# Three of the six choices of every token are gathered and added ahead of the last stage, by GpSimd

**Profile.** How to read it: one execution, slowest core, us unless ns; L and a number is a source line. 1 busy time by engine, 2 the same in 40 slices (tenths; PEclk the granted TensorE clock), 3 DMA queues, 4 the chain that set the end, 5 groups by cost and what they waited for, 6 DMA issues and landing times.

```text
span 1283.1 us, 24043 instructions
## 1 busy us (share of the span) xinstructions
PE 1153.5 (90%) x6894; PEld 1069.5 (83%) x6895; DVE 615.2 (48%) x1430; ACT 302.4 (24%) x562; POOL 525.4 (41%) x381
## 2 busy tenths in 40 slices
PE   4799887666997999999999999999999999998883
PEld 4788776556997999999999999999999999996772
DVE  4788888627332333333333333333333333357775
ACT  3333432232211222222122222222222222221110
POOL 3445765555004444144404404414444040037775
PEclk9889887868998999999999999999999999999996
DMA  6123535454166443344244234423442422247776
GB/s 247 50 101 115 197 141 199 175 212 165 33 225 224 163 149 98 130 144 141 82 149 149 78 137 148 149 82 141 147 143 82 149 74 79 77 134 247 245 239 192
DMA packets 74601, 187.09 MB, mean 146 GB/s; under 512 B 10448, under 2 KB 10448, under 8 KB 72000
## 3 DMA queue, kind: packets, MB, share of 16 engines
q1 hardware_dynamic: 53680, 103.80, 23.7%
q0 software_dynamic: 20880, 82.79, 18.8%
HBM read 115.51 MB, written 71.04 MB: 145 GB/s over the span
## 4 chain that ended last, share of the span: by engine, by line
PE 68%; issue 5%; POOL 5%; DVE 4%; DMA 4%; SPq 2%; ACT 1%; POOLq 0%; DVEq 0%; ACTq 0%
PE ps L656 36%; PE ps L677 19%; PE ps L646 4%; PE ps L666 3%; PE ps L619 3%; POOL raw L1642 2%; PE ps L608 1%; DMA tab<-y_dram,idx_now 1%; POOL x L1642 1%; DMA x<-y_dram,idx_now 1%; POOL sorted_dram L1520 1%; DMA sorted_dram<-tab 1%; DVE tail L991 1%; DVE acc L1279 1%; PE ps L569 1%
## 5 line engine op out<-in xcount | busy, mean ns | idle before, releaser
L656 PE MATMUL ps<-slots,tail 128*128 (+1 forms) x3360 | 580.4, 328 | 0.0
L656 PEld LDWEIGHTS ps<-slots,tail 128*128 128x128 f32 x3360 | 543.8, 191 | 0.0
L677 PE MATMUL ps<-slots,tail 128*128 (+1 forms) x1260 | 314.4, 394 | 10.5 <-DVE tail L991 10.2
L677 PEld LDWEIGHTS ps<-slots,tail 128*128 128x128 f32 x1260 | 233.6, 189 | 52.8 <-issue 6.9
L1580 POOL CAST slots<-raw 128x4352 fp32r<-128x4352 f32 x16 | 61.1, 3821 | 466.9 <-PE ps L677 376.5
L1256 DVE TENSOR_TENSOR arena<-arena,ps 128x352 f32<-128x352 f32 x140 | 72.7, 519 | 358.2 <-ACT arena L870 358.1
L807 ACT ACTIVATE tail<-ps 128x512 fp32r<-128x512 f32 (+2 forms) x296 | 151.3, 557 | 349.5 <-PE ps L646 320.0
L991 DVE TENSOR_TENSOR tail<-ps,tail 128x512 fp32r<-128x512 f32 (+2 forms) x296 | 178.3, 638 | 57.1 <-ACT tail L807 57.1
L870 ACT ACTIVATE arena<-ps 128x352 f32<-128x352 f32 x140 | 65.2, 466 | 458.7 <-PE ps L656 448.8
L1582 POOL TENSOR_TENSOR slots<-raw,slots 128x4352 fp32r<-128x4352 f32 x16 | 153.2, 9574 | 1.4
L1267 DVE COPY arena<-ps 128x512 f32<-128x512 f32 x108 | 74.7, 692 | 120.6 <-PE ps L677 120.6
(11 more groups left out here) (159 smaller groups left out, 746.3 us busy)
## 6 DMA issues: line engine op xcount, KB each, us to landing
arena<-sorted_dram SPq DMA_DIRECT2D x108, 256.0 KB, 2.6
y_dram<-arena SPq DMA_DIRECT2D x108, 256.0 KB, 2.1
raw<-w POOLq DMA_DIRECT2D x14, 1408.0 KB, 7.0
arena<-xn_dram SPq DMA_DIRECT2D x32, 256.0 KB, 3.7
raw<-w POOLq DMA_DIRECT2D x28, 256.0 KB, 7.5
sorted_dram<-tab SPq DMA_DIRECT2D x19, 256.0 KB, 2.0
acc<-x SPq DMA_DIRECT2D x8, 512.0 KB, 9.3
raw<-ctx_t SPq DMA_DIRECT2D x8, 512.0 KB, 3.3
```

What stands on the lines that cost most here:

```text
L656: mm = pe.matmul(bank, a[:, c, :], slots[:, bass.ds(off + at, INNER)], start=c == 0 and part == 0 and w == 0, stop=c == KC - 1 and part == 1)
L677: mm = pe.matmul(ps_y[j % 2], a[:, c, :], slots[:, bass.ds(off + at, D)], start=c == 0 and part == 0 and w == 0, stop=c == HC - 1 and part ...
```

**Starting point.**

| what | value |
|---|---|
| median of 3 runs | 1285.72 us (1279.93 to 1287.42) |
| the profiled execution | 1285.01 us, span 1283.1 us |
| PE, DVE, POOL busy | 90%, 48%, 41% of the span |
| L1279 DVE SCALAR_TENSOR_TENSOR (one gathered row tile added) | 749 ns each |
| L1642 POOL DMA_INDIRECT (one gather issued) | 1026 ns each, 0.3 us apart |
| casts of expert weights that follow the end of experts 10, 11, 12, 13 (L1580) | start at 894.80, 928.13, 981.39, 1028.06 us |
| last store to y_dram before the first gather | issued at 1136.01 us, 2.10 us to landing |

**Reference program.**

```
x = x + cross_attention(layernorm(x), W_qkv, W_o, ctx, keep 54)      # 2048 tokens, D = 512
h = layernorm(x)
scores = softmax(h @ gate_w.T)                                       # 16 experts
topk_w, topk_ids = top_k(scores, 6); topk_w /= topk_w.sum()
combine = einsum("tk,tke->te", topk_w, one_hot(topk_ids))
out = sum over e of combine[:, e] * swiglu(h, w13[e], w2[e])         # inner size 352
x = x + out + swiglu(h, sw13, sw2)                                   # shared part, inner size 704
```

**Change tried.** GpSimd gathers and adds choices 0, 1 and 2 of all tokens after experts 10, 11 and 12 are stored. For each of 16 tiles it issues one gather into a ring of four buffers, multiplies in place and adds to acc. The last stage gathers and adds choices 3, 4 and 5. The whole of y_dram is filled with zeros, in 14 transfers of 2 MB: one in each of the eight iterations of attention, six at the place where two were. SyncE issues them all.

```diff
-RING = 12
+EARLY = 3
+LATE = TOPK - EARLY
+LAST_CHOICE = EXPERTS - TOPK
+RING = UNROLL * LATE
+EARLY_RING = 4
...
+        ring_tail = ring[WSET // D:WSET // D + EARLY_RING]
...
+            def fill_y(part):
+                sp.dma_start(y_v[:, part * 8:part * 8 + 8, :], zeros.unsqueeze(1).broadcast_to([P, 8, D])).then_inc(y_filled, 16)
+
             def iteration(i):
                 if within(i - 2):
                     store_xn2(i - 2)
+                if within(i):
+                    fill_y(i)
                 if 1 <= i + 3 < BATCH if isinstance(i, int) else True:
                     sp.wait_ge(ct_split, i * 2 + 6)
                     load_ctx_t(i + 3)
@@ -455,6 +470,7 @@
                     rows = P if c < HC - 1 else rest
                     sp.dma_start(at[0:rows, c * D:(c + 1) * D], dn[c * P:c * P + rows, e, :]).then_inc(done, 16)
 
...
             for e in range(EXPERTS):
                 row = sp.value_load(pad_tab[0:1, e:e + 1], min_val=e * REGION, max_val=e * REGION + TOKENS)
                 sp.dma_start(sorted_dram[bass.ds(row, P), :], zeros).then_inc(padded, 16)
-            for half in range(2):
-                sp.dma_start(y_v[:, ROUTED - EXPERTS + half * 8:ROUTED - EXPERTS + half * 8 + 8, :],
-                             zeros.unsqueeze(1).broadcast_to([P, 8, D])).then_inc(padded, 16)
+            for part in range(BATCH, ROUTED // 8):
+                fill_y(part)
             for m in range(1, UNROLL):
                 sp.dma_start(sorted_dram[bass.ds(row + m * P, P), :], zeros).then_inc(padded, 16)
...
-            sp.wait_ge(padded, 16 * (EXPERTS + UNROLL - 1 + 2))
+            sp.wait_ge(padded, 16 * (EXPERTS + UNROLL - 1))
+            sp.wait_ge(y_filled, 16 * (ROUTED // 8))
...
-                    sp.wait_ge(row_added, (t + (1 - UNROLL)) * TOPK)
+                    sp.wait_ge(y_taken, used + (t + (1 - UNROLL)))
                     sp.dma_start(out_v[:, t - UNROLL, :], acc[:, t - UNROLL, :]).then_inc(out_stored, 16)
...
-            def add_row(n, t, j, k):
-
-                r = (j * TOPK + k) % RING
-                uses = UNROLL * TOPK // RING
-                nth = (j * TOPK + k) // RING + 1
-                dve.wait_ge(gathered[r], (t - j) * (16 * uses // UNROLL) + 16 * nth)
+            def add_row(t, j, k):
+
+                r = j * LATE + k
+                dve.wait_ge(gathered[r], (t - j) * (16 // UNROLL) + 16)
                 if k == 0:
-                    dve.wait_ge(y_taken, n + 1)
+                    dve.wait_ge(early_added, TILES * EARLY)
                 else:
-                    dve.wait_ge(row_added, t * TOPK + k)
-                dve.scalar_tensor_tensor(out=acc[:, t, :], in0=ring[r], scalar=wgt[:, t, k:k + 1],
+                    dve.wait_ge(row_added, t * LATE + k)
+                dve.scalar_tensor_tensor(out=acc[:, t, :], in0=ring[r], scalar=wgt[:, t, EARLY + k:EARLY + k + 1],
                                          in1=acc[:, t, :], op0=ALU.mult, op1=ALU.add).then_inc(row_added, 1)
 
-            def last_half(n, t, j, rows=True, last=False):
-
-                m = (j - 2) % UNROLL
-
-                def row(k):
-                    if rows:
-                        add_row(n - 2, t - 2, m, k)
-
-                row(0)
+            def add_last_tile(n, j, t):
+                dve.wait_ge(row_added, t * LATE + LATE)
+                add_tile(n, j, t)
+
+            def last_half(n, t, j, last=False):
+
+                m = (j - 1) % UNROLL
                 hidden_lo(n - 1)
-                row(1)
+                add_row(t - 1, m, 0)
                 if not last:
                     tokens_lo(n + 1, j + 1)
-                row(2)
+                add_row(t - 1, m, 1)
                 hidden(n)
-                row(3)
-                add_tile(n - 1, (j - 1) % UNROLL, t - 1)
-                row(4)
-                row(5)
+                add_row(t - 1, m, 2)
+                add_last_tile(n - 1, m, t - 1)
 
...
+            early = ring_tail
+
+            def early_gather(u):
+                k, t = u // TILES, u % TILES
+                if u >= EARLY_RING:
+                    pool.wait_ge(early_added, u - EARLY_RING + 1)
+                step.alone()
+                pool.indirect_dma_start(early[u % EARLY_RING], None, y_dram[:, :],
+                                        bass.IndirectOffsetOnAxis(rows_y[:, t, k:k + 1], 0)).then_inc(early_in[u % EARLY_RING], 16)
+
+            def early_add(u):
+                k, t = u // TILES, u % TILES
+                pool.wait_ge(early_in[u % EARLY_RING], u // EARLY_RING * 16 + 16)
+                step.alone()
+                pool.tensor_scalar(early[u % EARLY_RING], early[u % EARLY_RING], wgt[:, t, k:k + 1], None, ALU.mult)\
+                    .then_inc(early_scaled, 1)
+                pool.wait_ge(early_scaled, u + 1)
+                pool.tensor_tensor(acc[:, t, :], acc[:, t, :], early[u % EARLY_RING], ALU.add).then_inc(early_added, 1)
+
+            def early_choice(k):
+                first = k * TILES
+                pool.wait_ge(y_taken, TILES)
+                pairs_done = pool.value_load(pair_tab[0:1, LAST_CHOICE + k:LAST_CHOICE + k + 1], min_val=1, max_val=ROUTED // 2)
+                for j in range(2):
+                    pool.wait_ge(y_stored[j], pairs_done * 16)
+                for u in range(first, first + EARLY_RING - 1):
+                    early_gather(u)
+                for u in range(first, first + TILES):
+                    if u + EARLY_RING - 1 < first + TILES:
+                        early_gather(u + EARLY_RING - 1)
+                    early_add(u)
+
+            for n in range(4, SETS):
                 done = pool.value_load(end_tab[0:1, n - 4:n - 3], min_val=TILES + 1, max_val=TILES + ROUTED)
                 pool.wait_ge(down_mm, done)
                 split_into(n, n % SLOTS * SLOT)
-                if n == 16:
+                if n <= EXPERTS - 1:
+                    load_weights(w13_v, w2_v, n)
+                elif n == EXPERTS:
                     load_weights(sw13_v, sw2_v, 1)
+                if 0 <= n - 4 - LAST_CHOICE < EARLY:
+                    early_choice(n - 4 - LAST_CHOICE)
 
 
             used = load_used(pool)
             for j in range(2):
                 pool.wait_ge(y_stored[j], used * (16 // 2) - TILES * (16 // 2))
             pool.wait_ge(rows_y_ready, 2)
...
+            pool.wait_ge(early_added, TILES * EARLY)
+            for t in range(TILES):
+                for k in range(LATE):
+                    r = t % UNROLL * LATE + k
+                    if t >= UNROLL:
+                        pool.wait_ge(row_added, (t - UNROLL) * LATE + k + 1)
+                    step.alone()
+                    pool.indirect_dma_start(ring[r], None, y_dram[:, :],
+                                            bass.IndirectOffsetOnAxis(rows_y[:, t, EARLY + k:EARLY + k + 1], 0))\
+                        .then_inc(gathered[r], 16)
 
 
```

More of the change, by code:

```diff
@@ L264, in xattn_moe @@
         end_tab = sb("end_tab", [1, EXPERTS], I32)
+        pair_tab = sb("pair_tab", [1, EXPERTS], I32)
         ps = stack.enter_context(nc.psum_tensor("ps", [P, 8, 512], F32))
@@ L335, in xattn_moe @@
         zeros_made = sem("zeros_made")
+        y_filled = sem("y_filled")
         pads_ready = sem("pads_ready")
@@ L369, in xattn_moe @@
         gathered = [sem(f"gathered{r}") for r in range(RING)]
+        early_in = [sem(f"early_in{r}") for r in range(EARLY_RING)]
+        early_scaled = sem("early_scaled")
+        early_added = sem("early_added")
         row_added = sem("row_added")
@@ L456, in load_down @@
                     sp.dma_start(at[0:rows, c * D:(c + 1) * D], dn[c * P:c * P + rows, e, :]).then_inc(done, 16)
+            sp.wait_ge(zeros_made, 1)
             for i in range(-2, STEADY):
@@ L493, in _ @@
                     load_block(n, xn2_v, n, j)
-            sp.wait_ge(zeros_made, 1)
             sp.wait_ge(pads_ready, 1)
@@ L547, in _ @@
                     load_block(used + t, xn2_v, t, j)
-                    sp.wait_ge(row_added, (t + (1 - UNROLL)) * TOPK)
+                    sp.wait_ge(y_taken, used + (t + (1 - UNROLL)))
                     sp.dma_start(out_v[:, t - UNROLL, :], acc[:, t - UNROLL, :]).then_inc(out_stored, 16)
             for t in range(TILES - UNROLL, TILES):
-                sp.wait_ge(row_added, (t + 1) * TOPK)
+                sp.wait_ge(y_taken, used + (t + 1))
                 sp.dma_start(out_v[:, t, :], acc[:, t, :]).then_inc(out_stored, 16)
@@ L1404, in _ @@
             step.order()
+            step.did(dve.tensor_scalar(pair_tab[:, :], ends[0:1, :], 0.5, 0.25, ALU.mult, ALU.add))
+            step.order()
             ins = dve.tensor_scalar(end_tab[:, :], ends[0:1, :], float(TILES), None, ALU.add)
@@ L1458, in _ @@
             for j in range(1, UNROLL):
-                last_half(used + j, j, j, rows=j >= 2)
+                last_half(used + j, j, j)
             with dve.Fori(1, TILES // UNROLL - 1) as g:
@@ L1466, in _ @@
```

(6 more changed lines are left out.)

**Forecast.** TensorE was taken to bound the routed stage and, after the change, the last stage again. Sum: 1285.7 - 33 + 24 + 3 + 2 = 1282 us, put at 1281 as the tail may gain more, between 1264 and 1300.

**Outcome.** New time over old: 1.0422, so slower.

The changed kernel took 1338.72 us (median of 4 runs, 1335.52 to 1340.30), against 1285.73 us before: a ratio of 1.0422, with a 95% interval from 1.0392 to 1.0452. It is 53 us slower. The profiled execution has a span of 1337.2 us (1283.1 before).

The account below looks back on a forecast made before the run.

Parts of the forecast that it names:

- The last stage becomes bound by TensorE, a gain of 33 us: Last stage: three adds and three gather issues leave each block, so TensorE bounds it; sixteen blocks gain 2 us each.
- Four more fills ahead of the first sorted (routed) block add 24 us, with the clock: Where zeros are written: 8.4 MB on a saturated DMA take 22 us, and the clock restarting lower takes 2 us.
- The eight fills in attention cost 3 us: Attention: 16.8 MB of zeros meet a DMA with room, and are given 3 us.
- The weight splits come nearly in time, a loss of 2 us: GpSimd's 48 early units, 3.2 to 3.9 us each, fit between splits up to about 3.5 us; 2 us allowed.
- Only the last split was dated: GpSimd's split of the last shared weights must end by about 1135 us, having started its chain at 909.
- The strongest way to a slower kernel: GpSimd's early work: a unit takes 4.2 us, the last split and last stage come 34 us late, about 1313 us.

**Why the prediction was wrong.**

The forecast was 1281 us, slightly faster than before; the kernel took 1338.7 us. The main cause of the loss is that GpSimd's early gathers, multiplications and adds are too long for the gaps between its weight splits (the work that makes each expert's weights ready for TensorE). They delay the splits for expert 15 and for the second half of the shared weights, and TensorE stands still for 26.2 and 30.3 us. With the multiplication alone left out of the early work, both waits vanished and the kernel took 1275.0 us. The second cause is the writing of zeros to y_dram (the fills), which cost 30.8 us when it was added alone to the kernel before. Against both stands a gain of 34.9 us in the last stage.

- **The last stage becomes bound by TensorE, a gain of 33 us.** Right: it lasts 119.3 us instead of 154.2, and TensorE is busy all of a 50 us window inside it, with 304 matmuls instead of some 230.
- **Four more fills ahead of the first sorted (routed) block add 24 us, with the clock.** Right: the wait for that block grew from 8.0 to 30.3 us, at 373 to 383 GB/s. Of the 2 us for the clock less than 1 shows: the first 24 products behind the wait took 5.9 us, and 5.3 before. With the six fills issued from 272 to 367 us instead of from 383 to 405 us, between the block loads of the first shared stage, there was no wait, and the kernel took 1307.1 us, 31.6 us less.
- **The eight fills in attention cost 3 us.** Low, and no row stood behind it: the padding writes that follow begin 6.4 us later in the changed kernel, and 5.2 us later with the fills alone. In both kernels two of TensorE's waits for VectorE's router weights grow, from 5.5 and 6.1 us to 6.8 and 9.0 us in the changed one. What lengthens these waits was not isolated.
- **The weight splits come nearly in time, a loss of 2 us.** This step failed, by some 58 us, and it is nearly the whole miss. It came from a term that was sized too low. The forecast put a unit (gather one tile, multiply, add) at 3.2 to 3.9 us (its terms add up to 3.1 to 3.7), and itself found room for 3.5 us at most. The room was right: without the multiplication a unit took 3.1 us on average and the last split ended 21 us before it was needed, which over 48 units allows about 3.5 us. The length was not. The trace shows 4.8 us: 1.58 us to multiply instead of 0.5 to 1.1, 1.28 us to add instead of 1.1, and for the gather 1.02 us to issue and 0.78 us of idle time in front, 1.8 us where 1.5 had been allowed. The multiplication was priced from the rate of a cast of 4352 columns (0.88 ns a column, at the low end), and it is not a cast: with a scalar for each partition it took 3.1 ns a column.
- **Only the last split was dated.** The forecast asked when the split of the last shared weights would end, and not when that of expert 15 would. That one was late as well, and its 26.2 us came first. This did not add to the miss: GpSimd did not wait for TensorE in between, and the last split alone ended 58.4 us after the last stage could have begun.
- **The strongest way to a slower kernel** was named rightly: a unit of 4.2 us, the last split 34 us late, 1313 us. With the gathers issued two units ahead instead of three a steady unit did take 4.16 us, and then the waits for splits were 39.2 us together and the kernel took 1317.9 us. The agreement is in part luck, as the wait for the first gather of each choice brings the average to 4.4 us a unit. Every slower outcome together had been given a chance of 0.28, though the forecast's own sum left no room above 3.5 us a unit, and only 2 us had been put into the sum for it.

The Trainium skill, in "GPSIMD Engine Reference", section "Elementwise — side-by-side cycle accounting", measures 4497 ns for an add of two inputs over 2048 columns, which is 2.2 ns a column. This trace agrees: 9.57 us over 4352 columns is 2.20 ns. The early add of 512 took 1.28 us, 2.5 ns a column. The same page of the Trainium skill, in section "Engine selection", says that operations of one input run roughly at line rate. The cast agrees with that (3.82 us over 4352 columns, 0.88 ns), but the multiplication by a scalar of each partition does not: it took 1.58 us for 512 columns, more than the add of the same size, and here the measurement decides.

That length and not traffic or contention is the cause rests on two edits. Without the multiplication the unit is 3.06 us, all gathers and adds remain, and the waits for splits go from 56.4 us to none. With the multiplication kept and the gap in front of each gather cut from 0.78 to 0.15 us, the last split ends 18.0 us earlier and the waits go to 39.2 us. With the multiplication left out and the fills moved as well, the kernel took 1245.9 us against 1284.4 before. That number is for a kernel that adds the early rows without their weights; one that keeps the weights and has neither loss was not tried.

**What to carry to other kernels.**

Work put into the idle time of an engine is paid for by whatever stands behind it in that engine's order, so write down the time at which each such duty is needed (here one split per expert) and compare it with the measured length of one unit of the new work. In this kernel the last duty alone gives the whole loss, as nothing in GpSimd's order waited for TensorE in between. An idle share of 64%, as GpSimd had in the routed stage, says nothing of this: 77 us in one piece did not fit where an expert ends every 33 to 53 us. Price an operation from the same operation, not from another one's rate per column, and where the price is uncertain and the room small, count the overrun in full.

Writes that must only be finished by some later point belong where the DMA has room: the same 12.6 MB cost 30 us of waiting in front of a barrier and no measurable time in the stage ahead of it.

**What the runs showed of the hardware that had not been expected.**

- On GpSimd, a multiplication of 128x512 f32 by a scalar of each partition took 1.58 us, and an add of two such tiles 1.28 us.
- An indirect gather that waits for the result of the GpSimd instruction directly in front of it begins 0.78 us after that one ends; with the awaited add one unit further back the gap was 0.15 us.
- Through 24 us of full DMA use and 24 us of idle time, TensorE's granted clock went down to 0.50, the lower of its two levels. The first 24 products after the wait of 26.15 us took 6.65 us instead of 4.08.
